# Attention iterations of TensorE and ScalarE written out straight instead of looped, in a two-layer cross-attention and mixture-of-experts kernel

## The edit

TensorE's three passes over four iterations, and iteration 13 behind them, become a Python loop that writes out iterations 1 to 13; ScalarE's seven passes over two iterations become fourteen iterations written out. The instructions that compute, their order on each engine, the buffers and the semaphore counts are the same; the counts that were computed from the loop's register are constants now. The loops of VectorE, GpSimd and the DMA queue stay.

```diff
@@ -753,11 +753,8 @@
                 pe.wait_ge(row_taken, two + first + ROWS_HEAD)
                 first = l * ROWS_LAYER + ROWS_HEAD
                 iteration(l, 0, 0, 0, 2, "loop", first, follows=False)
-                with pe.Fori(0, NIT // NG - 1) as i:
-                    for k in range(1, NG + 1):
-                        it = NG * i + k
-                        iteration(l, it, k % 2, k % NG, (k + 2) % NG, "loop", first + ROWS_LOOP * it)
-                iteration(l, NIT - 3, 1, 1, 3, "loop", first + ROWS_LOOP * (NIT - 3))
+                for it in range(1, NIT - 2):
+                    iteration(l, it, it % 2, it % NG, (it + 2) % NG, "loop", first + ROWS_LOOP * it)
 
                 first = first + ROWS_LOOP * (NIT - 2)
                 iteration(l, NIT - 2, 0, 2, 0, "last but one", first, 0)
@@ -1031,9 +1028,8 @@
                         if j == 0:
                             copy_sums(l, it)
 
-                with act.Fori(0, NIT // 2 - 1) as i:
-                    for u in range(2):
-                        iteration(2 * i + u, u)
+                for it in range(NIT - 2):
+                    iteration(it, it % 2)
                 iteration(NIT - 2, 0, 0)
                 iteration(NIT - 1, 1, 1)
                 copy_sums(l, NIT)
```

## What the kernel has to compute

```python
def _L0_xattn_ref(query, key, value, qpos, kpos, Wq, Wk, Wv, Wo, bo):
    ...
    q = _rope(q, qpos)
    k = _rope(k, kpos)
    scores = jnp.einsum('bhqd,bhkd->bhqk', q, k) / jnp.sqrt(jnp.float32(dh))
    attn = jax.nn.softmax(scores, axis=-1)
    x = jnp.einsum('bhqk,bhkd->bhqd', attn, v)
    x = x.transpose(0, 2, 1, 3).reshape(B, Nq, C)
    return x @ Wo.T + bo
...
x = x + _L0_xattn_ref(_layernorm(x, axis=-1), ctx_1024, ctx_1024, ...)
x = x + _L0_ffn_ref(_layernorm(x, axis=-1), ...)
x = x + _L1_xattn_ref(_layernorm(x, axis=-1), ctx_1024, ...)
x = x + _L1_ffn_ref(_layernorm(x, axis=-1), ...)
```

## Baseline

| | |
|---|---|
| median of three runs | 2393.33 us (2389.66 to 2405.37) |
| the profiled execution | 2385.85 us, span 2384.1 us |
| TensorE busy | 2028.3 us (85% of the span) |
| VectorE busy | 1600.5 us (67%) |
| ScalarE busy | 1204.9 us (51%) |
| mean granted TensorE clock | 0.87 |
| first attention, iterations 0 to 15 | about 171 to 840 us of the span |
| second attention, iterations 0 to 15 | about 1195 to 1858 us of the span |

### Its profile

How to read it: one execution, slowest core, us unless ns; L and a number is a source line. 1 busy time by engine, 2 the same in 40 slices (tenths; PEclk the granted TensorE clock), 3 DMA queues, 4 the chain that set the end, 5 groups by cost and what they waited for, 6 DMA issues and landing times.

```text
span 2384.1 us, 41451 instructions
## 1 busy us (share of the span) xinstructions
PE 2028.3 (85%) x13100; PEld 1212.7 (51%) x13100; DVE 1600.5 (67%) x2299; ACT 1204.9 (51%) x2223; POOL 447.0 (19%) x399
## 2 busy tenths in 40 slices
PE   7768989888898879998898888988988699888881
PEld 3443433333343268885543343333333499887781
DVE  7765786776867146555967767767772566688882
ACT  4105675666767932222066667656668321344440
POOL 0500000000000005552000000000000205255445
PEclk9757898888979979998578889878899799999995
DMA  4853000000000080001100000000000402311113
GB/s 164 215 96 63 8 15 9 8 15 9 8 15 1 1 110 18 26 0 56 35 15 8 14 9 8 15 8 8 15 1 1 161 1 72 128 44 48 44 36 114
DMA packets 68035, 96.62 MB, mean 41 GB/s; under 512 B 9886, under 2 KB 47654, under 8 KB 67782
## 3 DMA queue, kind: packets, MB, share of 16 engines
q1 hardware_dynamic: 64838, 86.39, 14.1%
q0 software_dynamic: 3072, 8.39, 1.1%
HBM read 66.74 MB, written 33.31 MB: 42 GB/s over the span
## 4 chain that ended last, share of the span: by engine, by line
PE 58%; DVE 15%; issue 13%; POOL 5%; ACT 4%; DMA 2%; SPq 2%; POOLq 0%; DVEq 0%; ACTq 0%
PE ps L673 18%; PE ps L709 13%; PE ps L647 8%; DVE MXC L1435 6%; PE ps L811 4%; PE ps L813 3%; PE ps L812 3%; ACT PR L1014 3%; DVE VHH L1672 3%; POOL HL L1279 3%; DVE M L1474 2%; PE ps L638 2%; PE ps L662 2%; PE ps L632 2%; SPq L450 1%
## 5 line engine op out<-in xcount | busy, mean ns | idle before, releaser
L1014 ACT ACTIVATE PR<-ps 128x512 f32<-128x512 f32 (+1 forms) x1664 | 876.7, 613 | 400.0 <-PE ps L709 399.7
L1435 DVE TENSOR_REDUCE MXC<-ps 128x2 f32<-128x800 f32 (+1 forms) x896 | 844.2, 988 | 225.5 <-PE ps L647 223.2
L709 PE MATMUL ps<-QST,KSTK 50*128 50x512 f32 (+1 forms) x1664 | 524.5, 452 | 30.1 <-issue 11.5
L647 PE MATMUL ps<-KSTK,QST 48*128 48x400 f32 (+1 forms) x1792 | 426.1, 429 | 108.2 <-DVE MXC L1435 107.8
L673 PE MATMUL ps<-PR,VG 128*32 128x512 f32 (+1 forms) x3328 | 495.6, 671 | 12.0 <-ACT PR L1014 9.9
L647 PEld LDWEIGHTS ps<-KSTK,QST 48*128 48x128 f32 x1792 | 208.1, 199 | 411.3 <-DVE MXC L1435 330.7
L709 PEld LDWEIGHTS ps<-QST,KSTK 50*128 50x128 f32 (+1 forms) x1664 | 255.6, 199 | 242.5 <-ACT PR L1014 195.0
L1216 POOL COPY VG<-V 128x768 f32 (+1 forms) x64 | 32.0, 530 | 912.9 <-PE ps L673 912.9
L811 PE MATMUL ps<-VXH,VWH 128*128 128x256 f32 x624 | 177.8, 285 | 9.3 <-DVE VHF L1667 5.0
L812 PE MATMUL ps<-VXL,VWH 128*128 128x256 f32 x624 | 177.9, 285 | 0.0
L813 PE MATMUL ps<-VXH,VWL 128*128 128x256 f32 x624 | 177.7, 285 | 0.0
(11 more groups left out here) (187 smaller groups left out, 2660.2 us busy)
## 6 DMA issues: line engine op xcount, KB each, us to landing
QST<-q_parts SPq DMA_DIRECT2D x192, 64.0 KB, 2.1
RES<-in_w SPq DMA_DIRECT2D x24, 512.0 KB, 9.6
q_parts<-PARTS SPq DMA_DIRECT2D x16, 512.0 KB, 3.8
k_parts<-PARTS SPq DMA_DIRECT2D x16, 401.0 KB, 3.1
x_by_slot<-in_zeros SPq DMA_DIRECT2D x1, 5888.0 KB, 89.5
XROWS<-x_by_slot SPq DMA_DIRECT2D x23, 256.0 KB, 2.7
y_by_slot<-YROWS SPq DMA_DIRECT2D x23, 256.0 KB, 2.1
KSTK<-k_parts SPq DMA_DIRECT2D x6, 800.5 KB
```

Source lines behind the costliest of these rows:

```text
L647: last = nc.tensor.matmul(ps[:, bank + odd_head, 0:w], QST[row:row + NSTACK, kq * (HG // 2) + h, 128 * qt:128 * qt + 128], KSTK[row:row + ...
L709: nc.tensor.matmul(ps[0:KROWS[j], score_bank(tail, c), :], KSTK[row:row + NSTACK + 2, head, 128 * j:128 * j + KROWS[j]], QST[row:row + NST ...
L1014: nc.scalar.activation(PR[p_slot(u, j, h // 2)][0:rows, h % 2, :], ps[0:rows, score_bank(tail, HG * j + h), :], ACT.Exp, scale=DH ** -0.5) ...
L1435: nc.vector.reduce_max(MXC[:, :, pair, ch], ps[:, bank:bank + 2, 0:MAXCOLS[ch][1]], AX.X).then_inc(row_taken, 1)
```

## Forecast, written ahead of the run

The prediction took TensorE to set the pace in the attentions, busy 33.84 of 37.87 us per iteration at full clock. Its terms, 10 + 6 + 7 = 23 us, led from 2393 to 2370 us, range 2350 to 2390 us.

## Measured

The kernel now needs 4.1% less time.

The changed kernel takes 2298.11 us (median) against 2399.35 us for the kernel before, timed with it: a ratio of 0.9585, 95% interval 0.9532 to 0.9639. The profiled execution's span fell from 2384.1 to 2290.6 us.

A forecast was written before the change was run, and what follows sets the result against it.

The forecast's parts named there:

- the first two terms: In the attentions, idle time of TensorE: its own loop jumps, 10 us, and waits behind ScalarE's table loads, 6 us.
- The third term, the clock: Slow stretches at the heads of attention iterations: fewer pauses mean less slow clock, 7 us of a possible 25.
- TensorE's jumps back: Two unexplained waits in each attention, 5.1 and 6.4 us, go when written out; 10 of 11.5 us counted.
- Twelve table loads of ScalarE: At the heads of ScalarE's passes: twelve of 14 loads go, each saving 0.5 us of TensorE's waiting, 6 us.
- Straight code as a risk: Fetching long straight code costs 24 iterations about 2.5 us each, adding 60 us: about 2437 us; slower by over 1% 0.04.

## Looking back

### Why the prediction was wrong

It forecast 2370 us, 23 us faster, with a range down to 2350; 2298 us were measured, against 2399 us before. The direction and the idle time of the first two terms held. The third term, the clock, was too small by a factor of ten.

- **TensorE's jumps back, counted as 10 us.** Four unexplained waits of 2.44 to 4.00 us, 11.5 us in all, stood in the attentions before, and all are gone. The size was right as far as idle time goes. That a jump also costs clock was not in the term: with ScalarE already written out, writing out TensorE as well brought the time from 2346.7 to 2298.1 us, 49 us for some 12 us of idle time, and the four iterations behind the jumps from a granted clock of 0.85 or 0.86 to 0.92 or 1.00. The Trainium skill, "Runtime: NRT & Kernel Launch", section "Instruction fetch mechanics", says that a taken branch out of the instructions held breaks the sequential prefetch; by that rule a wait at each of TensorE's jumps is expected, and the trace agrees with its four waits.
- **Twelve table loads of ScalarE, counted as 6 us.** Twelve went, as said (14 to 2, 1.283 us each), and the direct cost came out as counted: TensorE's waits for the exponentials fell by 6.2 us, 0.52 us for each load. With TensorE written out and ScalarE still looped, but its first iteration peeled off so that the load left the loop, the time was 2306.6 us; with the loads in the loop it was 2367.4 us. So the loads were worth some 61 us, five for each, of which the direct 6 us are a tenth. The Trainium skill, "ScalarE activation tables: per-element evaluation and per-set limits", section "Table sets in the compiler and the runtime", says that the compiler places the loads block by block; the trace agrees, with one load at the head of each of the 14 passes and none inside.
- **The clock, counted as 7 us of a possible 25. This is the step that failed.** The attentions' granted clock rose from 0.88 and 0.88 to 0.92 and 0.97 (a value of 1.00 is 2.4 GHz, 0.50 is 1.2 GHz). The time at 1.2 GHz fell by about 182 us; at an estimated 0.41 us lost for each, read from two iterations of the changed kernel that differ in their clock alone (41.99 and 37.82 us), that is 75 us. The prediction had the price in hand, since an iteration took 43.32 us at a clock of 0.84 and 37.87 at 1.00, 5.45 us for each of about 26 iterations, some 140 us in all, and yet set the limit at 25.
- **Why it set the term so low.** It held one iteration behind a table load that ran at full clock against the link between pauses and clock. That was one of two full-clock iterations in 26; the 24 others were the evidence. The run that shows the link has neither a loop nor a table load: one extra exponential of 1.24 us, in ScalarE, at the head of six iterations of each layer of the changed kernel, raised the time from 2298.1 to 2351.7 us, and in its profiled execution, the slowest of four, the clock fell within 6 us of all twelve and stood at 0.87 and 0.88 over the attentions.
- **Straight code as a risk.** A wait for instructions in each iteration taken out of the loop would have given 2437 us. None appeared in the changed kernel.

The main cause, then: short pauses of TensorE, at twelve table loads of ScalarE and four jumps of its own, cost it its clock. Eleven of the twelve iterations with a table load at their head ran below full clock before; without the loads and jumps five of the same twelve do. Of the 98 us that the two attentions gained, about 18 are the pauses themselves and about 75 the stretches at 1.2 GHz. TensorE written out alone gained 30 us, ScalarE alone 51, both 101: while either kind of pause is left, it goes on costing clock.

A pause need not stand at the head of an iteration to cost time, but the place is not without effect. The same exponential in the middle of the iteration cost 70 us, against 54 at its head; yet the clock fell right behind it at two of the twelve pauses only, and its other falls in iterations 1 to 13 still stood at the iterations' heads. Why they become longer or more frequent then is open. A delay of the same order in the middle, made of extra matmuls in place of idleness, cost 32 us, and in its profiled execution, the fastest of four, little more than its direct 14 us, with the clock of the changed kernel. That points to idleness as the larger part; whether a shift in time alone costs clock was not settled. The Trainium skill, "TensorE: Matmul & The Clock Gate", section "Part 1: The HAM clock gate", says that the default state is throttled and that activity releases the throttle; the clock that fell behind each of the twelve pauses at a head agrees with it. With the pause in the middle, though, TensorE was busy for 48.68 us of a stretch of 50.00 and stayed at 1.2 GHz through all of it.

### What to carry to other kernels

Where the granted clock is below 1.00 in a stretch that TensorE paces, compare iterations of equal work at different clocks first: their difference, times the number of slow iterations, estimates what is to be had, and a pause's own length says little (here 1.24 us cost 4.5). Look for what interrupts the cadence on every engine that feeds TensorE, such as a table load at the head of each pass of a ScalarE loop. Peeling the first iteration off the loop took the load out here as well as unrolling did (2306.6 against 2298.1 us, within the intervals). Jumps of TensorE's own loop are the other thing to look for, as idle time put down to nothing in the profile.

### What the runs showed of the hardware that was not expected

- Once low, the clock can stay low for long while TensorE works: with the pause in the middle one iteration took 58.21 us at a granted clock of 0.56, TensorE busy for 55.55 of them, and the clock had fallen 26 us before the pause. With ScalarE alone written out an iteration with no load or jump at it took 50.31 us at 0.69.
- Iterations of the same straight code, with no pause, differ by their clock alone, from 37.82 us at 1.00 to 41.99 at 0.88 in one execution of the changed kernel. Whole executions differ too: the seven with the pause in the middle took 2342.37 us at a mean clock of 0.883 to 2376.32 at 0.864.
- A jump of TensorE's loop over four iterations left 2.44 to 4.00 us of idle time in the kernel before, while ScalarE's loop over two, without its table load, cost nothing that the time shows.
